# Softmax denominators of an attention kernel: VectorE turns the row sums by 32x32 blocks, ScalarE makes q's second copy, GpSimd copies k behind its subtraction

## The chip, the cores and the metric

The kernel runs on one core of one Trainium2 chip. The metric is device microseconds for one whole execution. Before the change it takes 3765.5 us (median of 3 runs, 3762.67 to 3766.19).

## What is computed

The input x is 8 images of 768 channels on 32x32 pixels, which makes 8 batches of 1024 tokens with 768 features. The layer normalises x by groups of channels, runs 12-head self-attention with 64 features a head, projects, and adds x:

```python
x = x + _L0_conv_ref(_gn(x), in_proj_w, in_proj_b, out_proj_w, out_proj_b)
# _L0_conv_ref, for each of the 8 batches and 12 heads:
qkv = xs @ in_proj_w.T + in_proj_b
scores = jnp.einsum('bhqd,bhkd->bhqk', q, k) / jnp.sqrt(jnp.float32(D_HEAD))
attn = jax.nn.softmax(scores, axis=-1)
out = jnp.einsum('bhqk,bhkd->bhqd', attn, v)
out = out.transpose(0, 2, 1, 3).reshape(b, s, c) @ out_proj_w.T + out_proj_b
```

Everything is float32. To get close to float32 out of fast matmuls, each operand is kept as a high part and a low part (xh and xl, ph and pl, ohs and ols, w_h and w_l), and a product is the sum of two or three matmuls of these parts.

## The kernel before

**Heads and steps.** The 96 heads (8 batches of 6 pairs of 2 heads) run one after the other, with no gap between them. A head has KT = 8 steps, t = 0 to 7, one for each tile of 128 keys; a pair has 16 steps, g = 0 to 15; s counts all 768 steps. One step handles 128 keys against all 1024 queries of the head.

In each step TensorE first makes the scores, four matmuls of 512 columns into the one tile `ps_s` (L996, L998). ScalarE takes their exponentials into `p_f` (L651) and rounds them to the high part `ph` (L655). GpSimd makes the low part `pl` by a subtraction (L556). VectorE adds the exponentials to `sums` [128 x 1024] (L812): after step 7, column q of `sums` holds the exponentials of query q, spread over 128 partitions, and its sum over the partitions is the softmax denominator of q. Two steps later TensorE multiplies by v into `ps_o` (`values`, L945 and L948, four matmuls). Each step also carries half of a *chain*: nine matmuls that project q and k, v, or the output into `ps_c` (L885, L903). And while a head runs, the row maxima of the next head are made in tile `ps_m`: TensorE makes score tiles for the maximum (`next_max`, L915, two matmuls each), VectorE reduces them (L737). Steps 2 and 6 hold one such tile, steps 3 to 5 two, steps 0, 1 and 7 none. All of it is written out by hand, with semaphores; each engine works through its own list in order.

**The denominators.** `ps_m` is free in steps 0 and 1 of the next head. At the end of step 0 TensorE turns `sums` there by eight 128x128 transposes (L1030). In step 1 VectorE reduces the result to `den` [128 x 8] (L778) and takes the reciprocal `dinv` (L780). At the end of step 1 TensorE turns `dinv` to [8 x 128] (L1034), and in step 2 VectorE copies that to `inv_row` (L801), behind its reading of the chain (`read_chain`, L715). The SP queue stores the row to memory and loads it back, spread over 64 partitions (`spread_rcp`). The first maximum tile of the next head overwrites `ps_m`, so in step 2 TensorE waits in `next_max` for `inv_copied`, behind the chain's nine matmuls.

**q and k.** A q/k chain ends in an odd step and is read in the even step behind it, t = 0 and t = 2 of each head. ScalarE writes the high part of k to partitions 64 to 127 of `ka`, that of q to partitions 0 to 63 of `qa` (L596, each 64 x 512); VectorE makes the low parts (L715 for k, L706 for q). GpSimd's `duplicate` then copies q's high part to partitions 64 to 127 of `qa` (L518) and k's high part to partitions 0 to 63 of `kb` (L520). It stands ahead of that step's subtraction in GpSimd's list. The maximum tiles need q's copy: in step 2 `max_tile` waits for `q_dup` (of the chain read in that same step), for `k_low`, and for `inv_copied`. k's copy is needed from step 0 of the next head on.

**The end of the head.** In step 1 ScalarE, behind its exponentials and its rounding, copies half of the old head's `ps_o` out (L662), then VectorE adds the other half (L825). For pairs 1 to 4 of a batch VectorE also has a piece of statistics (`statistics`, L679) in the steps g = 0, 1 and 5.

Of the kernel before, what the change touches and what calls it, by code (L numbers as in the profile page):

```python
# [11 lines left out]
P = 128  # L12
HALF = 512
D = 64
# [5 lines left out]
def conv_attention_kernel(nc, x, w_all, b_qkv, b_out, group_mean, out):  # L20
# [9 lines left out]
    UNIT = CT * P  # L30
    LAG = 2
# [87 lines left out]
    with ExitStack() as ctx:  # L119
# [34 lines left out]
        den = sb("den", [P, KT])  # L154
        dinv = sb("dinv", [P, KT])
        inv_row = sb("inv_row", [KT, P])
# [74 lines left out]
        den_turned = sem("den_turned")  # L231
        den_done = sem("den_done")
        inv_turned = sem("inv_turned")
        inv_copied = sem("inv_copied")
        den_inv = sem("den_inv")
# [57 lines left out]
        def _(sp):  # L293
# [35 lines left out]
            def spread_rcp(hd):  # L329

                sp.wait_ge(inv_copied, hd + 1)
                sp.dma_start(inv_dram[hd % 2].rearrange("(t p) -> t p", p=P), inv_row[:]).then_inc(inv_out, 16)
                sp.wait_ge(inv_out, 16 * (hd + 1))
                row = inv_dram[hd % 2:hd % 2 + 1, :].broadcast_to([D, S])
                first = D * (hd % 2)
                sp.dma_start(rcp[first:first + D, :, :].rearrange("p i s -> p (i s)"), row).then_inc(rcp_in, 16)
# [160 lines left out]
        def _(pool):  # L497
# [16 lines left out]
            def duplicate(c):  # L514

                name, n, h, i = c
                pool.wait_ge(qk_hi, 2 * nth[c])
                nc.gpsimd.tensor_copy(qa[D:P, h, half_of(i)], qa[0:D, h, half_of(i)]).then_inc(q_dup, 1)  # L518
                pool.wait_ge(q_dup, nth[c])
                nc.gpsimd.tensor_copy(kb[0:D, h, half_of(i)], ka[D:P, h, half_of(i)]).then_inc(k_dup, 1)  # L520
                pool.wait_ge(k_dup, nth[c])
# [14 lines left out]
            for s in range(TILES):  # L536
                n, g = divmod(s, STEPS)
                b, pair = divmod(n, PAIRS)
                if g % 2 == 0:
                    c = slots[n][g // 2 - 1] if g else slots[n - 1][7] if n else chains[4]  # L540
                    if c and c[0] == "qk":
                        wait(pool, p_lo, s)
                        wait(pool, o_norm, NH * (n if g >= 8 else n - 1))
                        wait(pool, o_lo, NH * (n - 1) + (2 if g > 8 else 1 if g > 6 else 0))
                        duplicate(c)
                if n and g in (6, 8):
                    o_low(n - 1, g // 8, oh[:], ol[:])
                if n and g in (4, 5):
                    normalise(n - 1, g - 4)
                pool.wait_ge(p_hi, s + 1)  # L550

                pool.wait_ge(p_sum, added(s))
                if unit_of(s) is not None:
                    pool.wait_ge(w_lo_done, unit_of(s) + 1)
                wait(pool, pv, s - 1)
                nc.gpsimd.tensor_tensor(pl[:, s % 2, :], p_f[:, s % 2, :], ph[:, s % PH, :].bitcast(F32), ALU.subtract).then_inc(p_lo, 1)  # L556
                if b + 1 < B and pair == PARTS and g == 10:
                    rstd(b + 1)
                    pool.wait_ge(gn_rstd, b + 2)
# [6 lines left out]
        def _(act):  # L566
# [22 lines left out]
            def read_chain(c):  # L589
                name, n, h, i = c  # L590
                if name == "qk":
# [3 lines left out]
                    for rows, dst in ((slice(D, P), ka), (slice(0, D), qa)):  # L595
                        nc.scalar.activation(dst[rows, h, half_of(i)], bank[rows, :], ACT.Identity,  # L596
                                             bias=ball[rows, col:col + 1]).then_inc(qk_hi, 1)
                elif name == "v":
# [78 lines left out]
        def _(dve):  # L677
# [93 lines left out]
            for s in range(TILES + 3):  # L771
# [4 lines left out]
                if hd and t == 1:  # L776
                    dve.wait_ge(den_turned, hd)
                    nc.vector.tensor_reduce(den[:], ps_m[:].rearrange("p (t k) -> p t k", k=P), AX_X, ALU.add).then_inc(den_done, 1)  # L778
                    dve.wait_ge(den_done, hd)
                    nc.vector.reciprocal(dinv[:], den[:]).then_inc(den_inv, 1)  # L780
# [17 lines left out]
                if hd and t == 2:  # L798
                    dve.wait_ge(inv_turned, hd)
                    wait(dve, inv_out, 16 * (hd - 1))  # L800
                    nc.vector.tensor_copy(inv_row[:], ps_m[0:KT, 0:P]).then_inc(inv_copied, 1)  # L801
# [4 lines left out]
                if s < TILES and t:  # L806
                    dve.wait_ge(p_exp, s + 1)
                    if t == 1:
                        wait(dve, den_turned, hd)
# [9 lines left out]
                if c and c[0] == "qk":  # L819
                    read_q(c)  # L820
                first = D * ((hd - 1) % 2)
# [22 lines left out]
        def _(pe):  # L844
# [135 lines left out]
            for s in range(TILES + 2):  # L980
# [42 lines left out]
                if hd and t == 0:  # L1023

                    pe.wait_ge(p_sum, (KT - 1) * hd)
                    wait(pe, max_copied, min(hd + 1, HEADS))
                    if s < TILES and b + 1 < B and pair == PARTS and g == 8:
                        pe.wait_ge(mean_read, b + 2)
                    for k in range(KT):
                        last = nc.tensor.transpose(ps_m[:, k * P:(k + 1) * P], sums[:, k * P:(k + 1) * P], ident[:])  # L1030
                    last.then_inc(den_turned, 1)
                if hd and t == 1:
                    pe.wait_ge(den_inv, hd)
                    nc.tensor.transpose(ps_m[0:KT, 0:P], dinv[:], ident[:]).then_inc(inv_turned, 1)  # L1034
# [7 lines left out]
                if s < TILES and b + 1 < B and pair == PARTS and g in (7, 9):  # L1042
                    pe.wait_ge(*((max_done, KT * (2 * n + 2)) if g == 7 else (den_inv, 2 * n + 1)))
# [53 lines left out]
```

## Time and profile before

| | |
|---|---|
| median of 3 runs | 3765.5 us |
| the profiled execution's own time | 3766.6 us |
| its span in the profile | 3764.8 us |
| TensorE busy | 3602.1 us, 96% of the span |
| VectorE busy | 2811.4 us, 75% |
| GpSimd busy | 2458.3 us, 65% |
| ScalarE busy | 2236.7 us, 59% |
| mean granted TensorE clock | 0.991 of full speed |

A busy share is the time in which an engine had an instruction under way, as a share of the span. Matmuls overlap: a 512-column matmul shows as 0.39 us long, and the next one starts 0.23 us behind it. So TensorE's idle time before an instruction counts from the end of the last one, and is 0.16 us shorter than the delay of its start.

### The profile page before, as it was taken

Reading aid. Unit: us, or ns where it says so; the run is one execution under the profiler, and the core shown is the slowest. Engines: PE = TensorE matmul, PEld = TensorE weight load, DVE = VectorE, ACT = ScalarE, POOL = GpSimd, SP = SyncE. Lnnn points to the kernel's source line nnn. Section 1 sums busy time; section 2 is a strip of 40 time slices with the busy share of each in tenths; the row PEclk is TensorE's granted clock in tenths of the full one; section 3 lists DMA queues with packets and bytes.
Section 4 is the critical chain, followed back from the end, with each engine's and each line's share of the span. In section 5 each row is a group of like instructions: output and inputs, shape, how many; then the busy total and the mean of one; then the engine's idle time right before and its main releaser. Section 6 shows DMA issues by size and latency. Waiting matters only on the chain.

```text
span 3764.8 us, 45148 instructions
## 1 busy us (share of the span) xinstructions
PE 3602.1 (96%) x15968; PEld 2859.6 (76%) x15968; DVE 2811.4 (75%) x2707; ACT 2236.7 (59%) x2422; POOL 2458.3 (65%) x1360
## 2 busy tenths in 40 slices
PE   7899899999999999999999999999999999999998
PEld 5667677777777777777787777877777777777876
DVE  6788877778777777777777777777777777777772
ACT  4656655556656565656656656655565656665652
POOL 2666676666766666667666766666666766676763
PEclk9999999999999999999999999999999999999999
DMA  3322333333323333233322333324333233322343
GB/s 102 100 89 89 108 112 105 115 114 123 120 98 125 103 119 119 96 134 113 132 99 99 130 112 127 101 101 138 114 108 112 99 137 103 125 96 85 121 151 127
DMA packets 184575, 423.25 MB, mean 112 GB/s; under 512 B 21920, under 2 KB 32800, under 8 KB 184352
## 3 DMA queue, kind: packets, MB, share of 16 engines
q1 hardware_dynamic: 184352, 420.37, 33.1%
q8 instruction: 128, 2.10, 0.2%
q14 instruction: 95, 0.78, 0.1%
HBM read 326.18 MB, written 93.72 MB: 112 GB/s over the span
## 4 chain that ended last, share of the span: by engine, by line
PE 75%; DVE 10%; ACT 5%; POOL 4%; issue 3%; DMA 1%; SPq 0%; POOLq 0%; DVEq 0%; ACTq 0%
PE ps_c L885 23%; PE ps_m L915 10%; PE ps_s L996 8%; PE ps_s L998 8%; PE ps_o L945 8%; PE ps_o L948 8%; PE ps_c L903 7%; DVE sums L812 4%; POOL pl L556 3%; ACT work L651 2%; PE ps_m L1030 2%; DVE nmx L737 2%; POOL qa L518 1%; ACT work L662 1%; DVE xl L699 1%
## 5 line engine op out<-in xcount | busy, mean ns | idle before, releaser
L556 POOL TENSOR_TENSOR pl<-work,ph 128x1024 fp32r<-128x1024 f32 x768 | 1873.1, 2439 | 1154.0 <-DVE sums L812 835.5
L651 ACT ACTIVATE work<-ps_s 128x1024 f32<-128x1024 f32 x768 | 785.0, 1022 | 1053.6 <-PE ps_s L998 1049.3
L737 DVE TENSOR_REDUCE nmx<-ps_m 128x1 f32<-128x1024 f32 x764 | 932.8, 1221 | 366.2 <-PE ps_m L915 366.1
L812 DVE TENSOR_TENSOR sums<-sums,work 128x1024 f32<-128x1024 f32 x576 | 890.3, 1546 | 107.7 <-ACT work L651 104.7
L655 ACT ACTIVATE ph<-work 128x1024 fp32r<-128x1024 f32 x768 | 815.2, 1061 | 24.3
L915 PE MATMUL ps_m<-ka,qa 128*128 128x512 f32 x1528 | 506.1, 412 | 96.3 <-POOL qa L518 48.7
L996 PE MATMUL ps_s<-qa,ka 128*128 128x512 f32 x1536 | 511.8, 414 | 20.0 <-DMA qb<-max_row 19.0
L945 PE MATMUL ps_o<-ph,v 128*128 128x512 f32 x1536 | 485.9, 397 | 8.0 <-DVE work L825 6.5
L998 PE MATMUL ps_s<-qb,kb 65*128 65x512 f32 x1536 | 486.9, 398 | 0.0
L948 PE MATMUL ps_o<-pl,v 128*128 128x512 f32 x1536 | 482.5, 395 | 3.6 <-POOL pl L556 3.6
L885 PE MATMUL ps_c<-xh,wqk_h 128*128 128x512 f32 x1152 | 452.6, 393 | 10.4 <-DVE xl L699 8.0
L885 PE MATMUL ps_c<-xl,wqk_h 128*128 128x512 f32 x1152 | 451.4, 392 | 0.0
L885 PE MATMUL ps_c<-xh,wqk_l 128*128 128x512 f32 x1152 | 451.0, 391 | 0.0
L915 PEld LDWEIGHTS ps_m<-ka,qa 128*128 128x128 f32 x1528 | 264.8, 191 | 232.7 <-DVE nmx L737 89.4
L945 PEld LDWEIGHTS ps_o<-ph,v 128*128 128x128 f32 x1536 | 291.9, 190 | 79.8 <-issue 9.5
L948 PEld LDWEIGHTS ps_o<-pl,v 128*128 128x128 f32 x1536 | 291.1, 190 | 72.8 <-POOL pl L556 5.6
L998 PEld LDWEIGHTS ps_s<-qb,kb 65*128 65x128 f32 x1536 | 292.6, 190 | 66.1
L996 PEld LDWEIGHTS ps_s<-qa,ka 128*128 128x128 f32 x1536 | 265.2, 191 | 83.7 <-issue 27.0
L885 PEld LDWEIGHTS ps_c<-xh,wqk_h 128*128 128x128 f32 x1152 | 217.4, 189 | 64.2 <-issue 9.4
L778 DVE TENSOR_REDUCE den<-ps_m 128x8 f32<-128x1024 f32 x96 | 117.5, 1224 | 191.8 <-PE ps_m L1030 191.8
L885 PEld LDWEIGHTS ps_c<-xh,wqk_l 128*128 128x128 f32 x1152 | 217.6, 189 | 46.3
L885 PEld LDWEIGHTS ps_c<-xl,wqk_h 128*128 128x128 f32 x1152 | 217.5, 189 | 45.4
(144 smaller groups left out, 4608.3 us busy)
## 6 DMA issues: line engine op xcount, KB each, us to landing
w_h<-wo_hi_scratch SPq DMA_DIRECT2D x86, 384.0 KB, 4.3
w_l<-wo_lo_scratch SPq DMA_DIRECT2D x86, 384.0 KB, 5.4
wqk_h<-w_hi_scratch SPq DMA_DIRECT2D x84, 384.0 KB, 4.1
wqk_l<-w_lo_scratch SPq DMA_DIRECT2D x84, 384.0 KB, 4.5
work<-inv_scratch SPq DMA_DIRECT2D x96, 256.0 KB, 3.6
o_scratch<-oh SPq DMA_DIRECT2D x94, 256.0 KB, 2.0
o_scratch<-ol SPq DMA_DIRECT2D x94, 256.0 KB, 2.3
work<-x_dram SPq DMA_DIRECT2D x90, 256.0 KB, 3.1
```

What stands on the lines that cost most here:

```text
L556: nc.gpsimd.tensor_tensor(pl[:, s % 2, :], p_f[:, s % 2, :], ph[:, s % PH, :].bitcast(F32), ALU.subtract).then_inc(p_lo, 1)
L651: nc.scalar.activation(p_f[:, s % 2, :], ps_s[:], ACT.Exp, scale=SCALE).then_inc(p_exp, 1)
L655: nc.scalar.activation(ph[:, s % PH, :], p_f[:, s % 2, :], ACT.Copy).then_inc(p_hi, 1)
L737: nc.vector.tensor_reduce(nmx[:, hd % 2, m:m + 1], bank[:], AX_X, ALU.max, negate=True).then_inc(max_done, 1)
L812: nc.vector.tensor_tensor(sums[:], p_f[:, (s - 1) % 2, :] if t == 1 else sums[:], p_f[:, s % 2, :], ALU.add).then_inc(p_sum, 1)
L885: last = nc.tensor.matmul(bank[:], ww[:, j, :], xx[:, j, half_of(i)], start=(j == 0 and k == 0), stop=(j == CT - 1 and k == 2))
L903: last = nc.tensor.matmul(bank[:], ww[:, j, :], oo[:, j, :], start=(j == 0 and k == 0), stop=(j == CT - 1 and k == 2))
L915: last = nc.tensor.matmul(bank[:, half_of(i)], qa[:, h, m * P:(m + 1) * P], ka[:, h, half_of(i)], start=True, stop=True)
L945: nc.tensor.matmul(ps_o[:, half_of(i)], v[:, n % 2, t, h, :], ph[:, u % PH, half_of(i)], start=(t == 0), stop=False)
L948: last = nc.tensor.matmul(ps_o[:, half_of(i)], v[:, n % 2, t, h, :], pl[:, u % 2, half_of(i)], start=False, stop=(t == KT - 1))
L996: nc.tensor.matmul(ps_s[:, half_of(i)], ka[:, h, rows], qa[:, h, half_of(i)], start=True, stop=False)
L998: last = nc.tensor.matmul(ps_s[:, half_of(i)], kb[0:D + 1, h, rows], qb[0:D + 1, h, half_of(i)], start=False, stop=True)
```

## The change

VectorE itself turns `sums` in blocks of 32x32 at the end of step 0 (one instruction, SBUF to `ps_m`), and adds each run of 32 columns up to `part` [128 x 32]: part[32b + k, c] is the sum of the 32 partitions of block b for query 32c + k. At the end of step 1 TensorE turns `part` by one transpose to [32 x 128]. In step 2 VectorE adds the four blocks to `den` [32 x 32] and takes the reciprocal straight into `inv_row`. ScalarE copies q's high part itself, right behind its two reads of the chain. GpSimd's `duplicate` keeps k's copy alone and stands behind the subtraction of its step.

```diff
@@ GpSimd
             def duplicate(c):
                 pool.wait_ge(qk_hi, 2 * nth[c])
-                nc.gpsimd.tensor_copy(qa[D:P, h, half_of(i)], qa[0:D, h, half_of(i)]).then_inc(q_dup, 1)
-                pool.wait_ge(q_dup, nth[c])
                 nc.gpsimd.tensor_copy(kb[0:D, h, half_of(i)], ka[D:P, h, half_of(i)]).then_inc(k_dup, 1)
...
-                if g % 2 == 0:
-                    c = slots[n][g // 2 - 1] if g else slots[n - 1][7] if n else chains[4]
-                    if c and c[0] == "qk":
-                        wait(pool, p_lo, s)
-                        wait(pool, o_norm, NH * (n if g >= 8 else n - 1))
-                        wait(pool, o_lo, NH * (n - 1) + (2 if g > 8 else 1 if g > 6 else 0))
-                        duplicate(c)
...
                 nc.gpsimd.tensor_tensor(pl[:, s % 2, :], p_f[:, s % 2, :], ph[:, s % PH, :].bitcast(F32), ALU.subtract).then_inc(p_lo, 1)
+                if g % 2 == 0:
+                    c = slots[n][g // 2 - 1] if g else slots[n - 1][7] if n else chains[4]
+                    if c and c[0] == "qk":
+                        pool.wait_ge(p_lo, s + 1)
+                        wait(pool, o_norm, NH * (n if g >= 8 else n - 1))
+                        wait(pool, o_lo, NH * (n - 1) + (2 if g >= 8 else 0))
+                        duplicate(c)
@@ ScalarE, read_chain
+                    act.wait_ge(qk_hi, 2 * nth[c])
+                    nc.scalar.activation(qa[D:P, h, half_of(i)], qa[0:D, h, half_of(i)], ACT.Copy).then_inc(q_dup, 1)
@@ VectorE
-                if hd and t == 1:
-                    dve.wait_ge(den_turned, hd)
-                    nc.vector.tensor_reduce(den[:], ps_m[:].rearrange("p (t k) -> p t k", k=P), AX_X, ALU.add).then_inc(den_done, 1)
-                    dve.wait_ge(den_done, hd)
-                    nc.vector.reciprocal(dinv[:], den[:]).then_inc(den_inv, 1)
...
                 if hd and t == 2:
-                    dve.wait_ge(inv_turned, hd)
+                    dve.wait_ge(part_turned, hd)
+                    nc.vector.tensor_reduce(den[:], ps_m[0:BLOCKS, 0:P].rearrange("c (b k) -> c k b", k=BLOCK), AX_X,
+                                            ALU.add).then_inc(den_done, 1)
+                    dve.wait_ge(den_done, hd)
                     wait(dve, inv_out, 16 * (hd - 1))
-                    nc.vector.tensor_copy(inv_row[:], ps_m[0:KT, 0:P]).then_inc(inv_copied, 1)
+                    nc.vector.reciprocal(inv_row[:], den[:]).then_inc(inv_copied, 1)
...
+                if hd and t == 0:
+                    dve.wait_ge(p_sum, (KT - 1) * hd)
+                    dve.wait_ge(max_copied, min(hd + 1, HEADS))
+                    nc.vector.transpose(ps_m[:], sums[:]).then_inc(sums_turned, 1)
+                    dve.wait_ge(sums_turned, hd)
+                    nc.vector.tensor_reduce(part[:], ps_m[:].rearrange("p (c k) -> p c k", k=BLOCK), AX_X, ALU.add).then_inc(part_done, 1)
@@ TensorE
-                if hd and t == 0:
-                    pe.wait_ge(p_sum, (KT - 1) * hd)
-                    wait(pe, max_copied, min(hd + 1, HEADS))
-                    if s < TILES and b + 1 < B and pair == PARTS and g == 8:
-                        pe.wait_ge(mean_read, b + 2)
-                    for k in range(KT):
-                        last = nc.tensor.transpose(ps_m[:, k * P:(k + 1) * P], sums[:, k * P:(k + 1) * P], ident[:])
-                    last.then_inc(den_turned, 1)
                 if hd and t == 1:
-                    pe.wait_ge(den_inv, hd)
-                    nc.tensor.transpose(ps_m[0:KT, 0:P], dinv[:], ident[:]).then_inc(inv_turned, 1)
+                    pe.wait_ge(part_done, hd)
+                    nc.tensor.transpose(ps_m[0:BLOCKS, 0:P], part[:], ident[:]).then_inc(part_turned, 1)
@@ SP, spread_rcp: the row is stored from 32 partitions of 32 values, before from 8 of 128
-                sp.dma_start(inv_dram[hd % 2].rearrange("(t p) -> t p", p=P), inv_row[:]).then_inc(inv_out, 16)
+                sp.dma_start(inv_dram[hd % 2].rearrange("(c k) -> c k", k=BLOCK), inv_row[:]).then_inc(inv_out, 16)
```

How the lists move, at three places. VectorE's list at the turn from the first pair to the second (steps g = 0, 1 and the start of 2 of pair 1). Before:

```order
L679 BN_STATS st<-xs 128x6
L778 TENSOR_REDUCE den<-ps_m 128x8
L780 RECIPROCAL dinv<-den 128x8
L812 TENSOR_TENSOR sums<-work 128x1024
L825 TENSOR_TENSOR work<-ps_o,work 64x1024
L679 BN_STATS st<-xs 128x6
L715 SCALAR_TENSOR_TENSOR ka<-ps_c,ball,ka 64x512
L801 COPY inv_row<-ps_m 8x128
L812 TENSOR_TENSOR sums<-sums,work 128x1024
L737 TENSOR_REDUCE nmx<-ps_m 128x1
```

And of the change, at the same place:

```order
L826 STREAM_TRANSPOSE ps_m<-sums 128x1024
L828 TENSOR_REDUCE part<-ps_m 128x32
L682 BN_STATS st<-xs 128x6
L813 TENSOR_TENSOR sums<-work 128x1024
L833 TENSOR_TENSOR work<-ps_o,work 64x1024
L682 BN_STATS st<-xs 128x6
L718 SCALAR_TENSOR_TENSOR ka<-ps_c,ball,ka 64x512
L798 TENSOR_REDUCE den<-ps_m 32x32
L802 RECIPROCAL inv_row<-den 32x32
L813 TENSOR_TENSOR sums<-sums,work 128x1024
L740 TENSOR_REDUCE nmx<-ps_m 128x1
```

The transpose and the large reduction stand in step 0 ahead of its statistics; the large reduction and the reciprocal are gone from step 1; step 2 has two small instructions ahead of its sum where it had one.

GpSimd's list around steps 6 to 11 of pair 1. Before:

```order
L531 TENSOR_TENSOR ol<-work,oh 128x512
L556 TENSOR_TENSOR pl<-work,ph 128x1024 x2
L518 COPY qa<-qa 64x512
L520 COPY kb<-ka 64x512
L531 TENSOR_TENSOR ol<-work,oh 128x512
L556 TENSOR_TENSOR pl<-work,ph 128x1024 x2
L518 COPY qa<-qa 64x512
L520 COPY kb<-ka 64x512
L556 TENSOR_TENSOR pl<-work,ph 128x1024 x6
```

And of the change:

```order
L532 TENSOR_TENSOR ol<-work,oh 128x512
L550 TENSOR_TENSOR pl<-work,ph 128x1024
L521 COPY kb<-ka 64x512
L550 TENSOR_TENSOR pl<-work,ph 128x1024 x2
L521 COPY kb<-ka 64x512
L550 TENSOR_TENSOR pl<-work,ph 128x1024 x6
```

The copies of q are gone, and k's copy follows the subtraction of its step. ScalarE's list at steps g = 9 and 10 of pair 0, of the change (before, the row L600 is not there and the rest is the same):

```order
L665 ACTIVATE work<-ps_o 64x1024
L597 ACTIVATE ka<-ps_c,ball 64x512
L597 ACTIVATE qa<-ps_c,ball 64x512
L600 ACTIVATE qa<-qa 64x512
L654 ACTIVATE work<-ps_s 128x1024
L658 ACTIVATE ph<-work 128x1024
```

q's copy stands ahead of the step's exponentials.

## Rows read from the trace of the kernel before

**Rows 1.** The page: busy us of each engine (share of the span), instructions.

```profile
PE 3602.1 (96%) x15968; PEld 2859.6 (76%) x15968; DVE 2811.4 (75%) x2707; ACT 2236.7 (59%) x2422; POOL 2458.3 (65%) x1360
```

**Rows 2.** The waits: engine, line, waited for: us in total, times, longest us.

```profile
DVE den L778 <- PE ps_m L1030: 191.8, 95, 8.0
...
PE ps_m L915 <- POOL qa L518: 48.7, 46, 3.0
PE ps_m L915 <- DVE nmx L737: 40.8, 57, 2.0
...
PE ps_m L915 <- DVE inv_row L801: 6.5, 25, 0.3
```

**Rows 3.** Timeline, TensorE, end of a step 0: start us, us, what [idle].

```profile
1591.80 0.39 PE L885 MATMUL ps_c<-xh,wqk_l 128*128 128x512 f32 x1
1592.03 1.03 PE L1030 MATMUL ps_m<-ident,sums 128*128 128x128 f32 x8
1592.82 0.71 PE L996 MATMUL ps_s<-qa,ka 128*128 128x512 f32 x2
1593.37 0.63 PE L998 MATMUL ps_s<-qb,kb 65*128 65x512 f32 x2
```

**Rows 4.** Timeline, VectorE, the same head: from step 0 into step 2.

```profile
1590.48 0.67 DVE L679 BATCH_NORM_STATS2 st<-xs 128x6 f32<-128x512 f32 x1
1593.10 1.22 DVE L778 TENSOR_REDUCE den<-ps_m 128x8 f32<-128x1024 f32 x1 [1.94 <-PE ps_m L1030]
1594.36 0.20 DVE L780 RECIPROCAL dinv<-den 128x8 f32<-128x8 f32 x1
1595.09 1.22 DVE L812 TENSOR_TENSOR sums<-work 128x1024 f32<-128x1024 f32 x1 [0.53 <-ACT work L651]
1597.23 1.23 DVE L825 TENSOR_TENSOR work<-ps_o,work 64x1024 f32<-64x1024 f32 x1 [0.91 <-ACT work L662]
...
1599.20 0.76 DVE L715 SCALAR_TENSOR_TENSOR ka<-ps_c,ball,ka 64x512 fp32r<-64x512 f32 x1
1599.98 0.28 DVE L801 COPY inv_row<-ps_m 8x128 f32<-8x128 f32 x1
```

**Rows 5.** Timeline, ScalarE, the same head, step 2.

```profile
1597.93 0.68 ACT L596 ACTIVATE qa<-ps_c,ball 64x512 fp32r<-64x512 f32 x1
1598.52 1.00 ACT L651 ACTIVATE work<-ps_s 128x1024 f32<-128x1024 f32 x1
```

**Rows 6.** Timeline, TensorE, the same head, step 2.

```profile
1599.67 0.39 PE L885 MATMUL ps_c<-xh,w_l 128*128 128x512 f32 x1
1600.32 0.74 PE L915 MATMUL ps_m<-ka,qa 128*128 128x512 f32 x2 [0.26 <-DVE inv_row L801]
```

**Rows 7.** Timeline, three engines, step g = 10 of another pair.

```profile
1177.42 2.41 POOL L556 TENSOR_TENSOR pl<-work,ph 128x1024 fp32r<-128x1024 f32 x1 [1.22 <-DVE sums L812]
...
1179.58 0.28 DVE L801 COPY inv_row<-ps_m 8x128 f32<-8x128 f32 x1
...
1179.89 1.69 POOL L518 CAST qa<-qa 64x512 fp32r<-64x512 f32 x1
1180.01 0.40 PE L903 MATMUL ps_c<-ohs,w_l 128*128 128x512 f32 x1
...
1181.72 0.70 PE L915 MATMUL ps_m<-ka,qa 128*128 128x512 f32 x2 [1.32 <-POOL qa L518]
```

**Rows 8.** Timeline, TensorE, step g = 2 of the last pair of a batch.

```profile
1370.14 0.69 PE L915 MATMUL ps_m<-ka,qa 128*128 128x512 f32 x2 [1.64 <-POOL qa L518]
```

**Rows 9.** Timeline, step g = 8 of a pair and the start of 9.

```profile
1553.82 1.01 ACT L651 ACTIVATE work<-ps_s 128x1024 f32<-128x1024 f32 x1
...
1556.52 0.71 PE L996 MATMUL ps_s<-qa,ka 128*128 128x512 f32 x2
```

**Rows 10.** One line's instructions: duration ns min/median/max.

```profile
L616 ACT ACTIVATE oh<-work x94: 612/623/634, 157.8 to 3673.6; 128x512 fp32r<-128x512 f32 x94
...
L687 DVE TENSOR_SCALAR g_nmean<-ps_m x8: 141/148/159, 13.8 to 3148.0; 128x1 f32<-128x1 f32 x8
```

More of the change, by code:

```diff
@@ L30, in conv_attention_kernel @@
     UNIT = CT * P
+    BLOCK = 32
+    BLOCKS = S // BLOCK
     LAG = 2
@@ L153, in conv_attention_kernel @@
         max_row = sb("max_row", [KT, P], F32R)
-        den = sb("den", [P, KT])
-        dinv = sb("dinv", [P, KT])
-        inv_row = sb("inv_row", [KT, P])
+        part = sb("part", [P, BLOCKS])
+        den = sb("den", [BLOCKS, BLOCK])
+        inv_row = sb("inv_row", [BLOCKS, BLOCK])
         oh = sb("oh", [P, HALF], F32R)
@@ L230, in conv_attention_kernel @@
         pv = sem("pv")
-        den_turned = sem("den_turned")
+        sums_turned = sem("sums_turned")
+        part_done = sem("part_done")
+        part_turned = sem("part_turned")
         den_done = sem("den_done")
-        inv_turned = sem("inv_turned")
         inv_copied = sem("inv_copied")
-        den_inv = sem("den_inv")
         bot = sem("bot")
@@ L808, in _ @@
                     if t == 1:
-                        wait(dve, den_turned, hd)
+                        wait(dve, sums_turned, hd)
                     else:
@@ L1042, in _ @@
                 if s < TILES and b + 1 < B and pair == PARTS and g in (7, 9):
-                    pe.wait_ge(*((max_done, KT * (2 * n + 2)) if g == 7 else (den_inv, 2 * n + 1)))
+                    pe.wait_ge(*((max_done, KT * (2 * n + 2)) if g == 7 else (part_done, 2 * n + 1)))
                     mean(b + 1, g // 9)
```

## The prediction

> **What bounds the kernel now.** I read the page first. TensorE is busy 96% of the span, VectorE 75%, GpSimd 65%, ScalarE 59% [rows 1]: TensorE is the bound, and only two things can shorten the run, work taken off its list and waits that end in front of its instructions. Then the waits. VectorE waits 191.8 us for the eight transposes, which costs nothing by itself, as VectorE is not the bound. What counts are TensorE's own waits in front of the maximum tiles of L915: 48.7 us behind q's copy (46 times), 6.5 us behind `inv_row` (25 times), 40.8 us behind the maxima of VectorE [rows 2]. The first two both fall in the steps t = 2. Last, the timeline of a head boundary on each engine, to see what stands ahead of those waits.
>
> **The transposes leave TensorE.** The last chain matmul of step 0 starts at 1591.80 and its slot is 0.23 us, so the transposes start at 1592.03; the next score matmul starts at 1592.82, and its second one about 0.10 us later than usual, as it sits behind short instructions (L996 x2 takes 0.71 us, where two such matmuls take 0.62) [rows 3]. So eight transposes cost 0.79 + 0.10 = 0.89 us of TensorE's time. The one at the end of step 1 stays one transpose. 96 x 0.89 = **85 us less**, if nothing else holds TensorE there.
>
> **What VectorE takes on in step 0.** A 32x32-block transpose of 128 x 1024 is nowhere in this trace. Instructions over 128 x 1024 of PSUM take 1.22 us (L778) [rows 4], and nothing says that a transpose of four-byte values keeps one value a cycle: my bounds are 1.2 us and, with four passes, 4.9 us. I take 1.3, by the nearest row. The Trainium skill ("Vector Engine (DVE) Microarchitecture Reference", section 3.8) has the transpose sustain one element per cycle per lane; by it 1024 elements are 1.07 us and a start. The reduction to `part` reads as many values as L778, 1.22 us. Cover: in step 0 VectorE is done at 1591.15 (L679) and then idles 1.94 us until the transposes are there, reduces for 1.22 and 0.20, and idles another 0.53 for the exponentials [rows 4]. The new pair ends at 1591.15 + 1.3 + 1.25 = 1593.7. TensorE comes 0.89 us earlier, so the exponentials end at 1595.09 - 0.89 = 1594.2: the sum of step 1 is not delayed. TensorE needs `part` at the end of step 1, at about 1595.7. So this costs **nothing**. The cover ends where the sum delays L825, which starts at 1597.23 - 0.89 = 1596.34 behind ScalarE: 1596.34 - 1591.15 - 1.25 - 1.3 leaves 2.6 us for the transpose.
>
> **Step 2: the `inv_row` wait grows.** Here TensorE could have started the maximum tile at 1599.67 + 0.23 = 1599.90. It started at 1600.32 [rows 6], 0.06 us behind the end of L801 (1599.98 + 0.28), which stands behind L715, L679 and L825 [rows 4]. This order stays, but L801 (0.28 us) becomes a reduction, a wait on it and a reciprocal of 32 values. The reduction reads 128 values a partition, as L801 does: 0.29, at most twice that for its strided reading. The wait is 0.05, as from L778 to L780. The reciprocal of 8 values takes 0.20 us [rows 4], an instruction on one value 0.148 [rows 10]: 8 ns a value, 0.39 us for 32; the lower bound is 0.20. So `inv_row` comes 0.29 + 0.05 + 0.39 - 0.28 = 0.45 us later (bounds 0.26 and 0.75). Read head by head, this wait of 0.42 us stands in 28 heads, the first heads of pairs with statistics [rows 2] (25 are counted there; in three more q's copy ended a moment later). There it becomes 0.37 + 0.06 + 0.45 = 0.88: 25 us in all.
>
> **Step 2: the wait for q's copy goes.** In another head TensorE's slot ends at 1180.01 + 0.23 = 1180.24, and L801 ended at 1179.86, in time. But q's copy could start only behind GpSimd's subtraction (1177.42 to 1179.83) and took 1.69 us beside VectorE's sum: TensorE starts at 1181.72, 1.48 us late [rows 7]. ScalarE ends its read of q 1.28 us before TensorE's slot (1598.61 against 1599.90) [rows 5, 6]. A ScalarE instruction over 512 values out of SBUF takes 0.62 us [rows 10], so q's copy is there 0.6 us before TensorE wants it. 46 waits of 48.7 us idle [rows 2], plus 0.16 each for the overlap of matmuls, are 56 us; the 25 `inv_row` waits add (0.26 + 0.16) each: 66.5 us now. What takes their place: the 25 us above; seven heads (last pair of a batch, where ScalarE itself is late by other work) keep their 1.64 + 0.16 each [rows 8], 12.5 us; in the 61 others `inv_row`, now up to 0.38 us early, comes 0.13 to 0.17 late: 9 us. Together 46.5: **20 us less**.
>
> **What ScalarE's copy delays.** It stands before the exponentials of steps 0 and 2, which come 0.64 us later (192 x 0.62 = 119 us of ScalarE in all, 59% to 62%). The next step's scores need them. The exponentials of step 8 end at 1554.83, and the scores of step 9 start at 1556.52 [rows 9]: 1.69 us, or 1.59 where no short matmuls stand between. Less 0.64 and 0.89 that is about 0.1 with the semaphore's way: TensorE may wait 0.1 us in 48 heads, **5 us more**. In the other even steps the margin is 1.6 to 2.6 us.
>
> **A later start of the maxima.** In step 2 VectorE's sum and first maximum stand behind the reciprocal. TensorE wants its second maximum tile 2.31 us behind the first; with `inv_row` at 0.1 late, sum 1.22, maximum 1.22, it waits some 0.15 us in the 46 second heads that had no such wait: **7 us more**.
>
> **GpSimd.** k's copy (0.61 us) is used from the next head's step 0 on, five or more steps later; behind the subtraction it is late for nobody, and the subtraction starts earlier. The SP queue stores `inv_row` in 32 pieces in place of 8, first used two steps on. Both nothing.
>
> **Sum.** 85 + 20 - 5 - 7 = 93 us. The profiled execution took 3766.6 us (span 3764.8 and 1.8 around it), so 3673.6; it stood 1.1 above the median: **3673 us**, 2.5% faster.
>
> **Rivals.**
> *The step-2 path takes most of it back.* TensorE's freed time is only worth what the path scores, exponentials, rounding, L662, L825, L679, L715, `inv_row` lets through. If that path grows by 0.9 us in place of 0.45 (small instructions slower, VectorE and GpSimd hindering each other), the 28 heads pay 0.45 more, the 46 second heads 0.4 and the maxima behind them as much: some 40 us, **3715 us**. For it: this path is already last in such heads [rows 6]. Against: its parts are bounded by rows.
> *The transpose is slow: slower than before.* The place is step 0 of each head; beyond 2.6 us every microsecond of it delays L825 and `inv_row`, 96 us a microsecond. It decides from 2.6 + 93/96 = 3.6 us on; at four passes, 4.9 us, TensorE loses 2.3 us a head, 221 - 93 = 128: **3895 us**. For it: no row shows a transpose on VectorE, four-byte values at that. Against: every VectorE instruction over 1024 values takes 1.2 us [rows 4]. The Trainium skill ("VectorE: DVE Perf Modes", rules for kernel authors) speaks against the change as well: transpose 128x128 on TensorE if PSUM will do as the destination.
> *The removal gives nothing.* If TensorE only waits for the exponentials in place of transposing, only step 2 changes: about **3753 us**. Against: 1.6 us of margin [rows 9].
>
> **How the numbers follow.** Chances: forecast 0.62 (3640 to 3695); step-2 path 0.20 (3695 to 3745); nothing from the removal 0.07; slow transpose 0.08; a larger gain than 3640, 0.03. The low end is the lower bound of the reciprocal and the maxima waits of 40.8 us shrinking too (93 + 14 + 20); the high end, 3720, holds half of the first rival. About 0.2% (7.5 us) is what a measurement can tell from no change. Faster 0.87, same 0.04, slower 0.09.
>
> **What would show it.** Right: no transposes of `sums` on TensorE; a transpose near 1.3 us; waits at L915 for q's copy near zero; waits for `inv_row` over 20 us; VectorE's share up from 75% to about 80% (1.5 us more a head); reciprocal near 0.4 us. Wrong: a transpose above 2.6 us; TensorE waiting for `part` in step 1 or for exponentials at steps 1, 3, 9, 11; ScalarE's copy far above 0.62.

## The result and the profile after

The changed kernel takes **3697.0 us** (median; 3696.3 to 3700.6), the kernel before 3765.6 beside it: a ratio of 0.982, with an interval of 0.981 to 0.983. That is 68.6 us less, where 92.5 were forecast: inside the range, a quarter short of the predicted gain. The profiled execution took 3697.6 us, with a span of 3695.6.

The page's first part, busy time of each engine, share of the span, instructions, beside [rows 1]:

```profile
PE 3538.8 (96%) x15200; PEld 2771.4 (75%) x15200; DVE 2972.7 (80%) x2803; ACT 2376.9 (64%) x2614; POOL 2361.0 (64%) x1168
```

TensorE's share is unchanged, but of a shorter span. VectorE went from 75% to 80%, as forecast, and ScalarE from 59% to 64%, where 62% was forecast. The instructions that the change adds, one row a line (duration in ns, minimum, median and maximum; first and last start):

```profile
L826 DVE STREAM_TRANSPOSE ps_m<-sums x96: 1241/1242/1260, 96.2 to 3634.3; 128x1024 f32<-128x1024 f32 x96
L798 DVE TENSOR_REDUCE den<-ps_m x96: 269/279/281, 103.8 to 3639.9; 32x32 f32<-32x128 f32 x96
L802 DVE RECIPROCAL inv_row<-den x96: 340/341/343, 104.1 to 3640.2; 32x32 f32<-32x32 f32 x96
L600 ACT ACTIVATE qa<-qa x192: 627/632/635, 28.4 to 3576.7; 64x512 fp32r<-64x512 f32 x192
L521 POOL CAST kb<-ka x192: 607/612/1495, 28.5 to 3582.3; 64x512 fp32r<-64x512 f32 x192
```

Every price was within 0.06 us: the transpose 1.24 (taken as 1.3, with a bound at 4.9), the reduction 0.28 (0.29), the reciprocal 0.34 (0.39), ScalarE's copy 0.63 (0.62). So the missing 24 us are not in what the new instructions take, but in who waits behind them. The waits of TensorE (line, waited for, us in total, times, longest), beside [rows 2]:

```profile
PE ps_m L923 <- DVE nmx L740: 48.5, 92, 1.8
PE ps_m L923 <- DVE inv_row L802: 35.9, 41, 2.5
PE ps_s L1004 <- DMA qb<-max_row: 17.1, 11, 4.5
...
PE ps_m L1033 <- DVE part L828: 1.0, 1, 1.0
```

The waits for q's copy (48.7 us) are gone. Those for `inv_row` grew from 6.5 to 35.9, those for the maxima from 40.8 us in 57 times to 48.5 in 92. A matmul of TensorE waited for `part` once in 96 heads.

These rows don't say in which step time was won. The next table does: a step is counted from its first score matmul to that of the next step, and its time is summed over the 48 pairs. The difference, changed kernel minus before, in us:

```
step g     0     1     2     3   4..7     8     9    10    11   12..15   sum
after  -37.3  -2.3 +18.5  +0.4   -0.6 -31.4  +2.8 -30.9 +14.1    -2.2  -68.9
```

Steps 0, 1, 8 and 9, where the transposes stood and their cover lies: -68.2. Steps 2 and 10, where `ps_m` and q's copy are waited for: -12.4. Step 11: +14.1.

Why step 11 grows can be read in one step g = 10 (timeline of three engines: start us, us, what [idle before, released by]):

```profile
1145.44 0.76 DVE L718 SCALAR_TENSOR_TENSOR ka<-ps_c,ball,ka 64x512 fp32r<-64x512 f32 x1
1145.55 0.63 ACT L600 ACTIVATE qa<-qa 64x512 fp32r<-64x512 f32 x1
1146.20 1.03 ACT L654 ACTIVATE work<-ps_s 128x1024 f32<-128x1024 f32 x1
1146.23 0.28 DVE L798 TENSOR_REDUCE den<-ps_m 32x32 f32<-32x128 f32 x1
1146.54 0.34 DVE L802 RECIPROCAL inv_row<-den 32x32 f32<-32x32 f32 x1
1146.94 0.73 PE L923 MATMUL ps_m<-ka,qa 128*128 128x512 f32 x2
1147.26 1.23 DVE L813 TENSOR_TENSOR sums<-sums,work 128x1024 f32<-128x1024 f32 x1 [0.38 <-ACT work L654]
1148.40 1.22 DVE L740 TENSOR_REDUCE nmx<-ps_m 128x1 f32<-128x1024 f32 x1
...
1149.68 0.50 PE L923 MATMUL ps_m<-ka,qa 128*128 128x512 f32 x1 [0.15 <-DVE nmx L740]
```

The copy L600 holds ScalarE until 1146.18. The exponentials L654 end at 1147.23, and VectorE, which had `inv_row` done at 1146.88, idles 0.38 us for them. Its sum, its maximum and TensorE's second maximum tile follow each other without a gap. In this step the second tile hangs on ScalarE's copy, not on `inv_row`. The prediction had put the late maxima down to `inv_row`, and had given step 2's exponentials 1.6 to 2.6 us of margin because it looked only at who needs the scores tile, not at the VectorE list behind them.

### The profile page after: what moved, and what is told of

Read it like the earlier page. It is cut to its first block, busy times and chain, and to the rows that moved or that the text cites. A ratio compares the mean times of both kernels' runs of the same rounds, so it can differ in the third digit from the quotient of the medians.

```text
span 3695.6 us, 43699 instructions
## 1 busy us (share of the span) xinstructions
PE 3538.8 (96%) x15200; PEld 2771.4 (75%) x15200; DVE 2972.7 (80%) x2803; ACT 2376.9 (64%) x2614; POOL 2361.0 (64%) x1168
## 4 chain that ended last, share of the span: by engine, by line
PE 68%; DVE 13%; ACT 11%; issue 6%; DMA 1%; POOL 0%; SPq 0%; ACTq 0%; POOLq 0%; DVEq 0%
PE ps_c L893 22%; PE ps_m L923 10%; PE ps_s L1004 7%; PE ps_s L1006 7%; PE ps_o L956 7%; PE ps_o L953 7%; PE ps_c L911 6%; ACT work L654 4%; DVE sums L813 4%; DVE nmx L740 3%; ACT work L665 2%; ACT ph L658 1%; ACT qa L597 1%; ACT ka L597 1%; DVE xl L702 1%
## 5 line engine op out<-in xcount | busy, mean ns | idle before, releaser
L654 ACT ACTIVATE work<-ps_s 128x1024 f32<-128x1024 f32 x768 | 788.6, 1027 | 826.5 <-PE ps_s L1006 818.7
L813 DVE TENSOR_TENSOR sums<-sums,work 128x1024 f32<-128x1024 f32 x576 | 889.6, 1544 | 123.3 <-ACT work L654 122.9
L923 PE MATMUL ps_m<-ka,qa 128*128 128x512 f32 x1528 | 507.4, 413 | 86.9 <-DVE nmx L740 48.5
L813 DVE TENSOR_TENSOR sums<-work 128x1024 f32<-128x1024 f32 x96 | 187.7, 1955 | 88.6 <-ACT work L654 88.6
```

Source lines behind the costliest of these rows:

```text
L654: nc.scalar.activation(p_f[:, s % 2, :], ps_s[:], ACT.Exp, scale=SCALE).then_inc(p_exp, 1)
L813: nc.vector.tensor_tensor(sums[:], p_f[:, (s - 1) % 2, :] if t == 1 else sums[:], p_f[:, s % 2, :], ALU.add).then_inc(p_sum, 1)
L923: last = nc.tensor.matmul(bank[:, half_of(i)], qa[:, h, m * P:(m + 1) * P], ka[:, h, half_of(i)], start=True, stop=True)
```

## The experiments

Each is compared with the kernel before, run beside it on the same chip; the kernel before took 3766.3 us beside e1 to e4, 3772.3 beside e5, e6, e10 and e11, and 3763.1 beside the others. So ratios are what can be compared across these groups.

### e1: the turn alone

Both copies stay on GpSimd ahead of the subtraction; VectorE turns the sums.

```diff
@@ GpSimd, duplicate (called ahead of the subtraction again)
+                nc.gpsimd.tensor_copy(qa[D:P, h, half_of(i)], qa[0:D, h, half_of(i)]).then_inc(q_dup, 1)
...
                 nc.gpsimd.tensor_copy(kb[0:D, h, half_of(i)], ka[D:P, h, half_of(i)]).then_inc(k_dup, 1)
@@ ScalarE, read_chain
-                    nc.scalar.activation(qa[D:P, h, half_of(i)], qa[0:D, h, half_of(i)], ACT.Copy).then_inc(q_dup, 1)
```

> The turn by VectorE alone; both copies stay with GpSimd, ahead of its subtraction, as before. Theory A (the copies and the turn act in different places and add up): steps 0, 1, 8 and 9 lose the transposes with no delay by ScalarE's copy, about 80 us; step 2 of the pairs pays the later inv_row as in the changed kernel, +18 us; the waits for q's copy in step 10 (over 30 us) stay; step 11 stays as before. Together about 3704 us. Rival B (the turn on VectorE hinders GpSimd through their shared memory access, and that is where the missing 24 us are): 3715 us or more, with GpSimd's subtractions longer on average than 2439 ns.

Measured: 3771.9 us, ratio 1.001 (1.0003 to 1.0022). Eighty-odd us of TensorE work are gone and the kernel is no faster, if anything 0.1% slower. By step, e1 minus before: -81.2 in steps 0, 1, 8 and 9 (-39.4 of it in steps 8 and 9), +15.8 in step 2, and **+68.7 in step 10**. TensorE's waits:

```profile
PE ps_m L923 <- POOL qa L521: 94.7, 48, 3.8
PE ps_m L923 <- DVE nmx L740: 38.4, 53, 2.1
PE ps_m L923 <- DVE inv_row L802: 30.3, 34, 2.6
```

The wait for q's copy has doubled from 48.7 us, and 91 of the 94.7 us lie in step 10. One such place in e1's timeline, steps 9 and 10:

```profile
1172.82 2.41 POOL L559 TENSOR_TENSOR pl<-work,ph 128x1024 fp32r<-128x1024 f32 x1
1173.49 2.83 DVE L813 TENSOR_TENSOR sums<-work 128x1024 f32<-128x1024 f32 x1 [0.56 <-ACT work L654]
1176.45 2.39 POOL L559 TENSOR_TENSOR pl<-work,ph 128x1024 fp32r<-128x1024 f32 x1 [1.22 <-DVE sums L813]
1178.85 1.15 DVE L813 TENSOR_TENSOR sums<-sums,work 128x1024 f32<-128x1024 f32 x1
1178.90 1.56 POOL L521 CAST qa<-qa 64x512 fp32r<-64x512 f32 x1
1180.61 0.69 PE L923 MATMUL ps_m<-ka,qa 128*128 128x512 f32 x2 [2.07 <-POOL qa L521]
```

Read it downwards: GpSimd's subtraction of step 8, VectorE's sum of step 9, GpSimd's subtraction of step 9 (which waits for that sum), q's copy, TensorE. TensorE's matmuls are nowhere in this chain. With the transposes gone the exponentials of step 9 come earlier, but VectorE's sum then lies beside GpSimd's subtraction and takes 2.83 us for 1.22. Its mean over 96 heads, before and e1 (groups of L812 and L813, its form in a head's step 1: busy us, mean ns, idle before it):

```profile
L812 DVE TENSOR_TENSOR sums<-work 128x1024 f32<-128x1024 f32 x96 | 153.2, 1596 | 55.2 <-ACT work L651 55.2
```

```profile
L813 DVE TENSOR_TENSOR sums<-work 128x1024 f32<-128x1024 f32 x96 | 194.3, 2024 | 77.4 <-ACT work L654 77.4
```

So in the second heads the earlier start is spent in the longer sum, GpSimd's subtraction ends when it did, counted from the start of step 8, and the 39.4 us won in steps 8 and 9 come back in step 10. And q's copy itself takes longer, as it now lies beside VectorE's sum of step 10. Before and e1 (groups of L518 and L521):

```profile
L518 POOL CAST qa<-qa 64x512 fp32r<-64x512 f32 x192 | 135.4, 705 | 70.9 <-ACT qa L596 59.6 <-POOL pl L556 0.2
```

```profile
L521 POOL CAST qa<-qa 64x512 fp32r<-64x512 f32 x192 | 160.4, 836 | 68.0 <-ACT qa L599 56.8
```

These 25.0 us more are all in step 10. 39.4 and 25.0 are 64.4 of the 68.7 us. The first heads' gain is not hidden there. That the whole comes out near nothing is chance: the hidden gain, the longer copy and the +15.8 of step 2 happen to add up to it.

### e2: the copies alone

The transposes stay on TensorE; ScalarE copies q and GpSimd copies k behind the subtraction.

```diff
@@ GpSimd, duplicate (now called behind the subtraction)
-                nc.gpsimd.tensor_copy(qa[D:P, h, half_of(i)], qa[0:D, h, half_of(i)]).then_inc(q_dup, 1)
@@ ScalarE, read_chain
                                              bias=ball[rows, col:col + 1]).then_inc(qk_hi, 1)
+                    act.wait_ge(qk_hi, 2 * nth[c])
+                    nc.scalar.activation(qa[D:P, h, half_of(i)], qa[0:D, h, half_of(i)], ACT.Copy).then_inc(q_dup, 1)
```

> The copies moved, the turn left to TensorE. Theory A: step 10 loses its wait for q's copy, -31 us, but ScalarE's copy makes the exponentials of step 10 0.64 us later, with them VectorE's sum and the first maximum behind it, so that TensorE waits for the second maximum tile in step 11: +14 to +20 us. Together about 3750 us. Rival (the wait in step 11 of the changed kernel comes from the later inv_row and not from the exponentials): step 11 as before, about 3734 us.

Measured: 3757.6 us, ratio 0.998 (0.997 to 0.999). Step 10 lost 45.6 us, and steps 3 and 11 gave 13.9 and 25.3 back. The waits for the maxima rose to 68.5 us in 112 times:

```profile
PE ps_m L915 <- DVE nmx L737: 68.5, 112, 2.0
```

The two halves together save 68.6 us; alone they cost 5.6 and save 8.7. **They don't add up.** The wait for q's copy takes the turn's gain in the second heads, and moving that copy sets it free. The copies alone win little, because steps 3 and 11 take 39.2 of the 45.6 us that step 10 gives.

### e11: which copy matters

VectorE turns the sums, GpSimd still copies q ahead, k's copy moves behind the subtraction. This is e1 plus the third part of the change.

```diff
+                if g % 2 == 0 and c and c[0] == "qk":
+                    pool.wait_ge(p_lo, s + 1)
+                    duplicate_k(c)
```

> The turn by VectorE, q's copy left with GpSimd ahead of its subtraction, only k's copy behind it. The trace of the turn alone (3772 us) shows GpSimd's list as the chain of steps 8 to 10: two copies, the low part of the output, a subtraction, VectorE's sum stretched beside it, the next subtraction, q's copy. Theory D (that chain takes back the time that TensorE gains in step 8): with 0.6 us less ahead of the first subtraction and the copy of k colliding with the sum behind it, step 10 gains 0.2 to 0.8 us in 48 heads, 3735 to 3762 us. Rival (what counts is only on which engine q's copy is): 3770 us within 3.

Measured: 3779.0 us, ratio 1.002 (1.001 to 1.003); TensorE still waits 95.5 us for q's copy. Against e1, step 10 is 8.3 us shorter and step 2 is 12.0 longer. The place of k's copy gives nothing.

### e3: k's copy back ahead of the subtraction

```diff
-                        pool.wait_ge(p_lo, s + 1)
+                        wait(pool, p_lo, s)
```

with the block around it moved ahead of the subtraction, the rest as in the changed kernel.

> The changed kernel with GpSimd's copy of k ahead of the subtraction of its step, as before. Theory C (k's copy behind the subtraction pushes the next subtraction into VectorE's low part of x in step 2 of the last pair of a batch, which takes 2.2 us in place of 1.45): step 2 of these seven pairs gains 0.8 us each, about 3691 us. Rival (the place of k's copy is without effect): 3697 us within 2.

Measured: 3699.7 us, ratio 0.982 (0.981 to 0.984), the same as the changed kernel. In step 2 it did what was expected: in the seven last pairs, where x's low part stands beside a delayed subtraction, that step fell by 5.6 us in all. But step 3 of the same pairs took 5.1 back, so the 3691 us did not come. With e11, k's copy is settled: GpSimd's part of the gain lies in **losing q's copy**, and k's may stand on either side.

### e4 and e5: q's copy later on ScalarE

If the exponentials are late by the copy, it should stand behind them. e4 does so in t = 0 alone (behind the rounding), e5 in t = 0 and 2 (behind the exponentials, ahead of the rounding). The edit of e5:

```diff
-                    act.wait_ge(qk_hi, 2 * nth[c])
-                    nc.scalar.activation(qa[D:P, h, half_of(i)], qa[0:D, h, half_of(i)], ACT.Copy).then_inc(q_dup, 1)
...
                         read_chain(c)
+                        q = c if c[0] == "qk" else None
...
                     nc.scalar.activation(p_f[:, s % 2, :], ps_s[:], ACT.Exp, scale=SCALE).then_inc(p_exp, 1)
+                    if q:
+                        copy_q(q)
```

> The changed kernel, ScalarE's copy of q in steps t = 0 behind the rounding of the step (it is needed only two steps later), in steps t = 2 where it was. Theory A: the scores of step 9 no longer wait for exponentials; steps 8 and 9 gain about 0.1 us each in 48 heads, 5 to 9 us in all, about 3690 us. Rival (steps 8 and 9 fell short of the forecast because of DMA waits or of the turn): 3697 us within 2.

> The changed kernel, ScalarE's copy of q behind the exponentials in all even steps. Theory A (ScalarE's copy ahead of the exponentials makes VectorE's sum and first maximum late, and that is the wait of 0.43 us in step 11): step 11 loses it, about -17 us; steps 8 and 9 gain 5 to 10 us as with the copy late in steps t = 0 alone; step 10 pays about 0.26 us in 40 heads, as q's copy now comes 0.4 us behind TensorE's slot, +10 us. Together about 3678 us. Rival (step 11 waits because of the later inv_row): step 11 unchanged, 3695 us.

Measured: e4 3686.3 us, ratio 0.978 (0.977 to 0.980); e5 3683.0 us, ratio 0.977 (0.975 to 0.978). e4 against the changed kernel: -6.6 in step 8 and -3.4 in step 9. Of these 10 us, 3.2 lie in step 8 of seven last pairs of a batch and are not ScalarE's copy (shown in the next section); the other 6.8 are. e5 against the changed kernel: **-14.6 in step 11**, all that step had lost, but +8.4 in step 10. TensorE now waits 29.2 us for q's copy, which comes too late, 8.7 of it in step 10 and 17.8 in step 2 of the last pairs:

```profile
PE ps_m L934 <- DVE nmx L751: 40.0, 54, 2.0
PE ps_m L934 <- ACT qa L610: 29.2, 59, 2.8
PE ps_m L934 <- DVE inv_row L813: 18.4, 30, 1.1
```

### e6 and e10: `den` and `inv_row` one step earlier

TensorE turns `part` behind three of the nine chain matmuls of step 1, and VectorE makes `den` and `inv_row` in step 1 behind its sum. e10 is e5 and e6 together.

```diff
@@ VectorE (the block moves behind the sum)
-                if hd and t == 2:
+                if hd and t == 1:
                     dve.wait_ge(part_turned, hd)
@@ TensorE
                         run_chain(c, js[0:1])
+                    if hd and t == 1:
+                        pe.wait_ge(part_done, hd)
+                        nc.tensor.transpose(ps_m[0:BLOCKS, 0:P], part[:], ident[:]).then_inc(part_turned, 1)
```

> The changed kernel, TensorE's transpose of part after three of the nine chain matmuls of step 1 and the small reduction and the reciprocal in step 1, between VectorE's sum and its reading of the output. Theory A (inv_row is the last thing in step 2): the step 2 waits of 0.77 us fall to about 0.1 in 28 heads and by 0.7 in the seven last pairs, -27 us; VectorE's sum then waits for the exponentials, so step 3 gives back about 0.35 us in 35 heads, +12 us. Together about 3682 us. Rival (the sum of step 1, stretched to 1.9 us beside GpSimd, leaves no room ahead of the reading of the output, which moves all behind it): step 2 unchanged or worse, 3697 us or more.

> Both: inv_row early, ScalarE's copy of q behind the exponentials in all even steps. Theory A: steps 2 and 10 wait about 0.37 us for q's copy, steps 3 and 11 no longer wait for the second maximum tile beyond what they did before. Together about 3660 us, the best of all. Rival: the sum of step 1 leaves no room, 3680 us or more.

Measured: e6 3706.2 us, ratio 0.983 (0.981 to 0.984): no gain. Steps 2 and 10 fell by 28.9 us, as theory had it, and steps 1, 3, 9 and 11 took 36.2 back. In the seven pairs 4 in which VectorE also makes the next batch's statistics, TensorE waits for `part` (+10.7 in step 9); in the rest the short transpose costs about 0.1 us amid the chain. e10 took 3679.5 us, ratio 0.975 (0.974 to 0.977), where 3660 was expected: not told apart from e5 by its interval. `inv_row` does bound step 2, but behind it other paths are nearly as late.

### e7 and e8: how much cover the transpose has

The same transpose is made twice (e7) or three times (e8); the extra ones are redundant work.

```diff
-                    nc.vector.transpose(ps_m[:], sums[:]).then_inc(sums_turned, 1)
-                    dve.wait_ge(sums_turned, hd)
+                    for k in range(3):
+                        nc.vector.transpose(ps_m[:], sums[:]).then_inc(sums_turned, 1)
+                        dve.wait_ge(sums_turned, 3 * (hd - 1) + k + 1)
```

> The changed kernel with VectorE's transpose of step 0 made twice (the same result twice, 1.24 us more of VectorE in each head). The prediction's cover (2.6 us for the transpose before anything is late, now 2.5 used): within 5 us of the changed kernel's 3697. Rival (the sum of step 1 lasts 1.95 us on average beside GpSimd's subtraction, so the reading of the output behind it has less room than the 1.24 us of a free sum gives): 0.3 to 0.5 us a head, 3725 to 3745 us.

> The transpose made three times, 2.48 us more a head. The prediction's cover: 1.1 us beyond it, in 96 heads 108 us, about 3805 us. Rival (less room, as for two): 3830 us or more.

Measured: e7 3709.1 us, ratio 0.986 (0.984 to 0.987); e8 3776.5 us, ratio 1.003 (1.002 to 1.004). A second 1.24 us is hidden in all ordinary heads; it costs 13.0 us in steps 9 and 10 of the seven pairs 4 that also make statistics for the next batch. A third costs 67.3 us more (0.70 a head), mostly in steps 2, 9 and 10. TensorE waits for `inv_row`, and at the end of step 1 for `part`:

```profile
PE ps_m L924 <- DVE inv_row L802: 84.1, 82, 2.8
...
PE ps_m L1034 <- DVE part L829: 21.7, 15, 3.6
```

With 3 x 1.243 = 3.73 us the gain is gone. That is near the 3.6 at which the prediction had the sign turn, though partly by luck: the gain that it divided was 93 us and not 69, and pairs 4 are hit first.

### e12 and e13: statistics out of the way

VectorE's piece of statistics leaves step 1, whose list is full, for step 6. e12 is e5 with it, e13 the changed kernel with it.

```diff
-STAT_STEPS = (0, 1, 5)
+STAT_STEPS = (0, 5, 6)
```

> q's copy behind the exponentials (3683 us) and the second and third pieces of statistics in steps 5 and 6 in place of 1 and 5, so that no statistics stand ahead of inv_row in 28 heads. Theory A (those heads wait for VectorE's path): their step 2 then waits for q's copy alone, 0.37 in place of 0.77 us: -11 us against the same kernel with the statistics in place, about 3672 us. Rival (VectorE is too full in steps 5 and 6): the sums or maxima there are late, 3683 us or more.

> The changed kernel with the statistics moved to steps 5 and 6 alone. Theory A: step 2 of 28 heads loses 0.68 of its 0.77 us, -19 us; the exponentials, 0.64 us late by ScalarE's copy, then hold the sum of step 2, and step 3 waits 0.3 to 0.4 us more, +10 us: about 3688 us. Rival (the exponentials do not hold it): 3678 us.

Measured: e12 **3673.5 us**, ratio 0.976 (0.975 to 0.977), the shortest time, though the kernel before was faster beside it too; e13 3691.4 us, ratio 0.981 (0.979 to 0.983), not told apart from the changed kernel. In e13 step 2 fell by 21.1 us and step 3 took 15.3 back. Moving q's copy behind the exponentials beats the changed kernel in three forms, e5, e10 and e12, with ratios of 0.975 to 0.977 against 0.982; among the three the intervals overlap.

## Why the prediction was right, and where it was not

**The transposes leave TensorE: right, 0.86 for 0.89.** Ordinary first heads fall by 0.80 us in step 0 and 0.06 in step 1. But "85 us less, if nothing else holds TensorE there" carried a condition that the text never priced. e1 shows that something does: GpSimd's path through q's copy takes the second heads' 39.4 us and 25.0 more. In the changed kernel the other part of the change lifts it. The terms were added as if they were independent, and the sum came near only because both were made; the same reasoning, made again for the turn alone, gave 3704, and it is 3772.

**VectorE takes it on for nothing: right.** One wait for `part` in 96 heads; e7 shows that even twice the transpose is nearly hidden. The cover was worked out with a sum of 1.22 us; beside GpSimd's subtraction it takes 1.95 on average (1.60 before). So the 2.6 us were too many for most heads, and e7 still finds another 1.24 us nearly free. The rival "slow transpose" fell with 1.24 us. e7 and e8 confirm its place and its cover: 2.49 us are nearly hidden (2.6 was the bound), 3.73 us are not. Its price of 96 us a microsecond was too high: 1.13 us beyond the cover would be 108 us, and e8 took 79.5 more than the changed kernel. The Trainium skill ("Vector Engine (DVE) Microarchitecture Reference", section 3.8) has one element per cycle and lane, 1.07 us and a start: the trace agrees with 1.24. The Trainium skill's rule to transpose 128x128 on TensorE ("VectorE: DVE Perf Modes", rules for kernel authors) is about a full 128x128 transpose, and a sum over partitions doesn't need one. With q's copy on ScalarE the blocks on VectorE win, 0.982 for the changed kernel against 0.998 for e2; with it on GpSimd they win nothing (e1, 1.001).

**What ScalarE's copy delays: the mechanism right, the size off.** 5 us were given; steps 0, 1, 8 and 9 fell short of 96 x 0.86 = 82.6 by 14.4. In 41 second heads it is 0.19 us each (7.8 us), where 0.1 was forecast, and e4 returns 6.8 us there. Another 4.8 us are missing in the seven last pairs of a batch, but not through ScalarE's copy. There TensorE waits for a transfer (`qb<-max_row`) at the start of step 8: 0.9 us in the first of the seven and 1.6 in the others, before the change 0.9 and 1.5. In three of the seven the step takes 3.97 us, 0.80 less than the 4.77 before; in four it takes 5.6, and there TensorE's granted clock falls behind the wait. Two stretches of the changed kernel, one of each kind (length, busy us and instructions of TensorE, its weight loads, VectorE, ScalarE, GpSimd; granted clock, DMA share, GB/s):

```profile
916.42:919.62 3.20, 3.20 (x15) 2.63 (x14) 3.13 (x4) 3.00 (x4) 3.20 (x2) 1.00 0.00 0
1365.14:1368.34 3.20, 3.20 (x10) 2.44 (x10) 3.13 (x4) 3.02 (x4) 3.20 (x2) 0.57 0.03 5
```

Before the change one of the seven was like that, in e4 two, in e7 and e13, which leave ScalarE's copy where it is, two each, and in e5 and e12, which move it, four and five. So this loss does not follow the place of the copy; what decides it is open. The last 1.7 us are missing in the first heads, 0.6 of them because the very first has no transposes to lose.

**Step 2: 12.4 us for 20.** q's waits went, as forecast, and `inv_row` took their place with 35.9 us. The seven last pairs were to keep their 1.64 us [rows 8]; their step 2 grew by 0.97 each, 6.8 us of the missing 7.6. One of them (three engines):

```profile
1327.73 2.42 POOL L550 TENSOR_TENSOR pl<-work,ph 128x1024 fp32r<-128x1024 f32 x1
1329.00 2.23 DVE L702 SCALAR_TENSOR_TENSOR xl<-xs,g_rstd,xh 128x1024 fp32r<-128x1024 f32 x1
1331.26 0.76 DVE L718 SCALAR_TENSOR_TENSOR ka<-ps_c,ball,ka 64x512 fp32r<-64x512 f32 x1
1332.36 0.34 DVE L802 RECIPROCAL inv_row<-den 32x32 f32<-32x32 f32 x1
...
1332.76 0.73 PE L923 MATMUL ps_m<-ka,qa 128*128 128x512 f32 x2 [2.40 <-DVE inv_row L802]
```

x's low part starts 1.27 us into GpSimd's subtraction and takes 2.23 us, where the shortest of its kind in the trace before the change took 1.27; `inv_row` stands behind it. In e3, with k's copy ahead of the subtraction, step 2 of these pairs is 5.6 us shorter and step 3 is 5.1 longer: the place of k's copy decides in which of the two steps the time is lost, and not how much.

**A later start of the maxima: the step that failed.** 7 us were forecast (0.15 in 46 heads, though 0.10 + 1.22 + 1.22 - 2.31 is 0.23), step 11 alone grew by 14.1, and the cause named was `inv_row`. e5 takes ScalarE's copy from in front of the exponentials and returns 14.6; e6 makes `inv_row` early and returns none of it (+6.8 in step 11). So it was the exponentials: ScalarE's copy, VectorE's sum, the first maximum, TensorE's second tile. e2 has it too, +25.3 with the transposes in place.

**GpSimd and SP: nothing, as forecast.** For k's copy e3 and e11 show it; no run takes the store in 32 pieces alone, but GpSimd's wait for the row that is loaded back was 8.1 us before and is 8.5. The first rival, "the step-2 path takes most of it back", had named slower small instructions or VectorE and GpSimd hindering each other. The instructions were as short as priced. Hindrance is in the last pairs' 6.8 us of step 2, and the rest of the 24 us went by other ways; but for the turn alone the hindrance is what decides. The measured 3697.0 lies 2 us inside the band that this rival was given (3695 to 3745, chance 0.20), and not in the forecast's own (3640 to 3695). So the time alone speaks for neither, and only the waits and e4 to e6 tell them apart.

**ScalarE's share** was to be 62%. 2236.7 + 119 us over the forecast 3673.6 are 64%, which is what the page shows; the shorter span had been left out.

The table sums up (forecast, measured, in us):

```
steps 0, 1, 8, 9   -85 +5 = -80     -68.2
steps 2, 10              -20        -12.4
maxima, step 11           +7        +14.1
the rest                   0         -2.4
sum                      -93        -68.9
```

## What to carry to other kernels

Where work leaves the busiest engine, follow the other engines' chain through the same stretch as if that engine took no time at all: if a path of two helpers ends last there, the gain waits for that path, and two edits that each do next to nothing alone may give 2% together. Where an instruction is put ahead of another in a side engine's list, don't stop at the first reader of the delayed result: follow it through the next engine's list to the next wait of the bound engine. And on an engine that serves two customers, the place within the list is worth as much as the choice of engine: ScalarE's copy ahead of the exponentials gives 0.982, behind them 0.977.

## What the runs showed of the hardware

**VectorE and GpSimd nearly exclude each other** where VectorE reads two tensors out of SBUF. GpSimd's copy takes 0.61 us alone, and beside VectorE's sum 1.69 [rows 7] or 1.56 (e1's timeline above). VectorE's sum takes 1.22 us alone, and 2.83 beside GpSimd's subtraction in e1's timeline; the subtraction, which started first, keeps its 2.41. Two instructions of VectorE from the stretch of [rows 7]:

```profile
1177.54 1.22 DVE L825 TENSOR_TENSOR work<-ps_o,work 64x1024 f32<-64x1024 f32 x1 [0.25 <-ACT work L662]
1179.89 1.23 DVE L812 TENSOR_TENSOR sums<-sums,work 128x1024 f32<-128x1024 f32 x1
```

L825 lies wholly beside the subtraction of 1177.42 and is not held: it reads one of its two tensors from PSUM. L812 and q's copy start together at 1179.89, and the copy is the one that is held. The Trainium skill ("GPSIMD Engine Reference", section 1, Specifications) says that the two share their SBUF interfaces, with contention when a VectorE instruction has two SBUF inputs; the traces agree.

**A wait of 1.6 or 2.4 us can cost more than its idle time.** Behind the wait at 1332.76 above, TensorE's granted clock fell to the 1.2 GHz level. Two stretches (columns as under "What ScalarE's copy delays"):

```profile
1332.70:1333.70 1.00, 0.94 (x4) 0.82 (x5) 0.61 (x2) 0.97 (x2) 0.00 (x0) 1.00 0.03 4
1333.70:1336.90 3.20, 3.20 (x10) 2.47 (x9) 3.20 (x4) 2.84 (x4) 1.88 (x1) 0.51 0.03 5
```

For the first 1.0 us after the wait the clock is full, for the next 3.2 us it is half (0.51), and matmuls start 0.42 us apart where they started 0.23 apart: 3.2 x 0.49, about 1.6 us lost on top of the 2.4. The trace has seven such waits for `inv_row`, of 2.2 to 2.5 us, one in each of the seven last pairs. The clock fell behind four of them, and behind four of the seven waits for the transfer in step 8, of 0.9 to 1.6 us. e1, which has more long waits, had 214 matmul starts 0.40 to 0.47 us apart; the changed kernel had 129, and so had the kernel before. At 0.19 us each the 85 more are 16 us, an estimate from these rows: about as much of e1's time is the clock.
